# Unused products moved in a perceiver kernel, its context rows loaded in 16 transfers, its exponential table loaded early

## The edit

In the three self-attentions without rotation of keys and queries (level 0, and the mixtures of levels 1 and 2), four of the six unused products between `scores(1)` and `scores(2)` go between `scores(0)` and `scores(1)`. A `Norm` with `onward` issues 18 unused products instead of 10. The self-attention of level 0, which alone has no turned norm, issues 16 at its end. ScalarE computes one exponential of a constant column at the start of each self-attention. The context rows come in 16 transfers (four batches each, 80 and 6 partitions), where they came in two.

```diff
--- before.py
+++ after.py
@@ -34,6 +34,7 @@
 GROUP = BANK // P
 GROUPS = TILES // GROUP
 KCH = 86
+ROWS_AT_ONCE = 4
 KSIZES = (86, 86, 85)
 MASKED = -1e30
 LN_EPS = 1e-5
@@ -407,7 +408,7 @@
     def on_tensor(self, pe):
         nc, PS = self.env.nc, self.env.PS
         if self.busy is not None:
-            stay_busy(self.env, 10, self.busy)
+            stay_busy(self.env, 18 if self.onward else 10, self.busy)
         for i, tiles in enumerate(self.pieces):
             for t in tiles:
                 pe.wait_ge(self.tile_normed, t + 1)
@@ -459,6 +460,7 @@
         q = [env.sb(s, f"q{g}", [P, BANK]) for g in halves]
         kbd = [env.sb(s, f"k_spread{g}", [P, nb, 4, SEQ]) for g in halves]
         kb4 = env.sb(s, "k_bias_spread", [P, 4])
+        first_exp = env.sb(s, "first_exp", [P, 1])
         v = env.v_own
         sc = env.sb(s, "scores", [P, UNITS, 2, GROUP, 4, SEQ])
         probsT = sc[:, :, :, :, :, :].rearrange("p u c t h k -> p u (c t) (h k)")
@@ -613,6 +615,8 @@
                     keys(1)
                     queries(1)
                 scores(0)
+                if not (rope or qk_rope):
+                    stay_busy(env, 4, TURNED[0])
                 scores(1)
                 if rope:
                     pe.wait_ge(S["k_rotated"], 2)
@@ -626,7 +630,7 @@
                     pe.wait_ge(S["qr_ready"], 2)
                     project(KR[1], ("kr", "krs"), kvsrc, 1, "kr_projected")
                     pe.wait_ge(S["kr_ready"], 2)
-                stay_busy(env, 6, TURNED[0])
+                stay_busy(env, 6 if rope or qk_rope else 2, TURNED[0])
                 scores(2)
                 turn(0)
                 scores(3)
@@ -645,6 +649,8 @@
                 project_out(1)
                 if norm.turned is not None:
                     norm.on_tensor(pe)
+                else:
+                    stay_busy(env, 16, 7)
 
             @block.scalar
             def _(act):
@@ -685,6 +691,7 @@
                     nc.scalar.activation(attT[:, g * BANK:(g + 1) * BANK], PS[:, SCORES[g][0], :], ACT.Identity,
                                          bias=w("vb") if biases else 0.0).then_inc(S["attT_ready"], 1)
 
+                nc.scalar.activation(first_exp[:, :], ident[:, 0:1], ACT.Exp)
                 keys(0)
                 if rope or qk_rope:
                     values()
@@ -1143,7 +1150,7 @@
                     pe.wait_ge(S["probsT_ready"], t + 1)
                     if t == 0:
                         pe.wait_ge(S["qb_ready"], 1)
-                        pe.wait_ge(rows_loaded, 2 * LOADED)
+                        pe.wait_ge(rows_loaded, 2 * BATCH // ROWS_AT_ONCE * LOADED)
                     if t >= 2:
                         pe.wait_ge(S["cx_ready"], t - 1)
                     for i in range(3):
@@ -2411,8 +2418,10 @@
                 ctx_rows = env.sb(late, "ctx_rows", [KCH, BATCH, 3, D])
 
                 def load_rows(sp):
-                    for r in (slice(0, 80), slice(80, KCH)):
-                        sp.dma_start(ctx_rows[r, :, :, :], dram["ctx_rows"][r, :, :, :]).then_inc(rows_loaded, 16)
+                    for b in range(0, BATCH, ROWS_AT_ONCE):
+                        for r in (slice(0, 80), slice(80, KCH)):
+                            sp.dma_start(ctx_rows[r, b:b + ROWS_AT_ONCE, :, :],
+                                         dram["ctx_rows"][r, b:b + ROWS_AT_ONCE, :, :]).then_inc(rows_loaded, 16)
 
                 mixture("L2f_", Y, 8, 512, TOKENS // 4, ACT.Relu, 8 ** -0.5, False,
                         lambda t: Norm(env, t, X, zT, onward=(qT, env.w("L3x_q"), env.w("L3x_qb")), busy=2), load_rows)
```

## The computation

```python
# self-attention, in essence, with 16 heads
q, k, v = z @ Wq + bq, z @ Wk + bk, z @ Wv + bv
p = softmax((q @ k.T) * scale)          # 32 x 32 for each batch and head
x = x + (p @ v) @ Wo + bo
z = layernorm(x)
# level 0: an int8 matmul follows; levels 1 and 2: this attention stands inside a mixture of experts
# level 3: cross-attention with the context rows themselves as keys and values
p = softmax(mask((z @ Wq + bq) @ (ctx @ Wk + bk).T * scale))
x = x + p @ (ctx @ Wv + bv)
```

## Where the time went without the edit

| | us |
|---|---|
| time, median of 3 runs | 1408.23 (1408.22 to 1409.44) |
| the profiled execution | 1410.59 |
| its span | 1408.8 |
| TensorE (PE) busy | 1235.7, 88% of the span |
| VectorE (DVE) busy | 715.5, 51% |
| ScalarE (ACT) busy | 486.9, 35% |
| GpSimd (POOL) busy | 131.9, 9% |
| mean granted TensorE clock | 0.936 of full speed |

### One profiled run, no edit

The page is one execution under the profiler, slowest core; times in us unless marked ns, Lnnn a source line. Parts: engine busy times, 40 slices in busy tenths (PEclk is TensorE's granted clock), DMA queues, the critical chain, the costliest instruction groups (busy, mean ns, idle before and its releaser), DMA issues. The chain is left out here.

```text
span 1408.8 us, 42749 instructions
## 1 busy us (share of the span) xinstructions
PE 1235.7 (88%) x18361; PEld 880.5 (62%) x18361; DVE 715.5 (51%) x2152; ACT 486.9 (35%) x1278; POOL 131.9 (9%) x217
## 2 busy tenths in 40 slices
PE   6989877999888899899999999999877799987889
PEld 3767545778645899765555555555455477754556
DVE  3777566888775555523333333333565412256533
ACT  2444434766542233241111111111324143424223
POOL 2222001121100134200000000000000000000000
PEclk8999889999979899999999999999997899988899
DMA  7000000000000222000000000000005011000011
GB/s 281 2 1 2 2 2 1 2 2 2 2 1 1 76 90 75 1 2 3 3 3 3 3 3 3 3 3 3 1 3 122 31 31 45 15 1 1 2 38 37
DMA packets 7992, 31.90 MB, mean 23 GB/s; under 512 B 919, under 2 KB 2967, under 8 KB 7480
## 3 DMA queue, kind: packets, MB, share of 16 engines
q1 hardware_dynamic: 7822, 29.41, 6.8%
HBM read 28.88 MB, written 0.53 MB: 21 GB/s over the span
## 5 line engine op out<-in xcount | busy, mean ns | idle before, releaser
L2080 PE MATMUL banks<-scored_ctxT,h_spread 128*8 128x257 f32 x2048 | 123.6, 381 | 13.6 <-DVE h_spread L2203 13.6
L2092 PE MATMUL banks<-projected_ctx,probsT_spread 128*8 128x128 f32 x4096 | 124.3, 273 | 0.0
L984 ACT ACTIVATE probs<-banks,minus_top 128x257 f32<-128x257 f32 x192 | 89.0, 474 | 78.6 <-DVE minus_top L1017 78.6
L2092 PEld LDWEIGHTS banks<-projected_ctx,probsT_spread 128*8 128x8 f32 x4096 | 102.0, 89 | 19.9 <-DVE probsT_spread L2174 10.7
L1712 DVE SCALAR_TENSOR_TENSOR X<-banks,gate_col,X 128x128 f32<-128x128 f32 x128 | 44.8, 351 | 127.6 <-PE banks L1675 122.4
L1692 ACT ACTIVATE hidden<-banks,expert 128x512 f32<-128x512 f32 x96 | 66.0, 687 | 124.2 <-PE banks L1663 123.8
L2080 PEld LDWEIGHTS banks<-scored_ctxT,h_spread 128*8 128x8 f32 x2048 | 49.7, 89 | 87.0 <-DVE h_spread L2203 40.0
L401 POOL TENSOR_TENSOR rstd<-var_eps,constants 128x4 f32<-128x4 f32 (+3 forms) x29 | 30.4, 1048 | 774.1 <-DVE var_eps L370 774.1
L1675 PEld LDWEIGHTS banks<-expert,hidden 128*128 128x128 f32 x768 | 88.3, 192 | 7.7 <-issue 7.7
L1663 PE MATMUL banks<-zT,expert 128*128 128x512 f32 x192 | 89.1, 615 | 3.3 <-DVE X L1719 3.3
L1675 PE MATMUL banks<-expert,hidden 128*128 128x128 f32 x768 | 88.3, 275 | 0.0
(11 more groups left out here) (339 smaller groups left out, 2255.5 us busy)
## 6 DMA issues: line engine op xcount, KB each, us to landing
expert<-L1f_experts_dram SPq DMA_DIRECT2D x16, 514.0 KB, 3.5
ctxT<-ctxT_dram SPq DMA_DIRECT2D x1, 4112.0 KB, 14.6
expert<-L2f_experts_dram SPq DMA_DIRECT2D x8, 514.0 KB, 3.5
ctx_rows<-ctx_rows_dram SPq DMA_DIRECT2D x1, 3840.0 KB
weights<-weights_dram SPq DMA_DIRECT2D x1, 3809.0 KB, 23.1
expert<-L3f_experts_dram SPq DMA_DIRECT2D x8, 257.0 KB, 2.7
constants<-constants_dram SPq DMA_DIRECT2D x1, 530.0 KB, 5.1
X<-x_dram SPq DMA_DIRECT2D x1, 512.0 KB, 4.3
```

The source lines that it names most:

```text
L984: nc.scalar.activation(probs[k % 2][:, c, 0:KEYS], PS[:, bank_of(k, c), 0:KEYS], ACT.Exp, bias=ntop[k % 2][:, c:c + 1], accum_out=total[k ...
L2080: last = nc.tensor.matmul(PS[32 * j:32 * j + 8, SCORES[x], 0:KEYS], hbd[:, j, HALF * x + i, :], keysT[:, 8 * j + HALF * x + i, :], start=i ...
L2092: last = nc.tensor.matmul(PS[32 * j:32 * j + 8, CTX, 0:D], pT[x][:, c, j, i, :], rows[:, 8 * j + HALF * x + i, c, :], start=x + i + c == 0 ...
```

## Measured

New time over old: 0.9873, so faster.

| | before | after |
|---|---|---|
| time, median, us | 1408.84 (1408.22 to 1416.22, 4 runs) | 1394.69 (1387.52 to 1398.59, 4 runs) |
| ratio after / before | | 0.9873, 95% interval 0.9833 to 0.9913 |
| the profiled execution, us | 1410.59 | 1398.54 |
| its span, us | 1408.8 | 1396.8 |
| its mean granted clock | 0.936 | 0.946 |

The ratio is a gain of 17.9 us, with 12.3 to 23.5 us as the interval. It is not the quotient of the two medians, which differ by 14.2 us.

The account below looks back on a forecast made before the run. Bound taken: a chain between TensorE's score products and VectorE's softmax, moved by waits or falls of TensorE's clock. Terms -3.3 - 1 - 3.4 - 1 + 0.7 = -8.0 us gave 1400.2 us, range 1394 to 1407 us.

Parts of the forecast that it names:

- the joints lie in idle time and cost 0.7 us: Products added at stage ends: mostly in idle time, eight more cost about 0.5 us where TensorE was in time; 0.7 us net loss.
- The moved products: Four products in TensorE's wait hold the clock: 3.4 us less in the first mixture, 1 in first self-attention, 1 in second mixture.
- The 16 transfers: Second mixture's attention: pieces an eighth as long let instructions through sooner, saving 3.3 us of TensorE's 3.7 us stop.
- The early table load: ScalarE's early load of the exponential table in self-attention: hidden behind the moved products' gain, no size of its own.
- The other side: Instructions stay late, the clock falls as before, longer unused runs delay joints 2 to 3 us: 1410.5 us; slower had chance 0.07.

## Looking back

### Why the prediction was wrong on the joints, and near on the rest

The prediction was a gain of 8.0 us; measured were 17.9 us (12.3 to 23.5), and 19.3 us (14.3 to 24.4) when the changed kernel was timed again.

**The main cause.** TensorE spends less time at its low clock level, half of full speed: 133 us on the mean, where it was 178 us. One program's runs show what that is worth: in 28 runs of the kernel before, each us less at the low level went with 0.33 us less of span. At this ratio the 45 us less are 15 of the 19.5 us between the mean spans. That is an estimate, since the ratio is a mean over all stretches: from 199 to 222 us the granted clock rose from 0.72 to 0.94, which is some 10 of the 45 us, and the stretch became no shorter. What the rest of the gain is was not isolated; the attention of the second mixture, 3.2 and 2.8 us shorter in the two profiles of the changed kernel, is part of it. Put alone into the kernel before, each of the three parts saves time: the products added at the ends of stages 8.7 us, the products moved between the score groups 6.5 us, the context rows in 16 transfers 5.1 us. The first had been forecast as a loss of 0.7 us.

**The step that failed: "the joints lie in idle time and cost 0.7 us".** The joints are the products added at the ends of stages: 16 behind the first self-attention, 18 for 10 in the norms with a projection behind them. With them alone the kernel took 8.7 us less (5.5 to 11.9 us; ratio 0.9938, 0.9916 to 0.9961). The whole change without them kept a gain of 9.4 us, against 19.3 us with them. The prediction priced the added products as instructions that delay what stands behind them, and gave no row for the 0.7 us. It did not ask what they do to TensorE's clock. With the joints alone TensorE's mean time at the low level was 151 us, against 178 us in the runs of the kernel before beside them.

**That it is the work, and not the place of later instructions,** was tested. TensorE's stops without a semaphore come ahead of the same product by count, so more products ahead move them to another point of the program, and that could have been the gain. With products of 2 columns in place of 512, the same number in the same places, the kernel before gained nothing that could be measured (ratio 0.9992, 0.9954 to 1.0029), and the whole change with such narrow products was at 0.9925 (0.9896 to 0.9954), as without the joints (0.9933). Each of these intervals overlaps a little with that of the kernel with full products, 0.9916 to 0.9961 and 0.9827 to 0.9899, but both pairs say the same. TensorE's mean time at the low level says it too: 176 us with the narrow products alone, against 181 us in the runs of before beside them; and in the whole change 133 us with full products, 161 us with narrow ones, 158 us without.

**Where in the program the 8.7 us arise stays open.** They do not arise at level 0's joints themselves, where the clock rises and the stretch keeps its length. One way was seen: in an execution of the changed kernel without the joints the granted clock was 0.65 at the first joint and 0.66 some 30 us on, in the next cross-attention, where eight score products took 1.13 us instead of 0.71; from the int8 product to the end of that cross-attention it was 6.4 us longer than in the kernel before. But of the seven profiled executions without full products at level 0's joints only two show this, one the longest and one the second longest of the twelve executions of its kernel, and of the four with them none, which is too few to tell from chance. The profile of before has 0.52 at that joint and no loss behind it, so its rows could not show this one. The Trainium skill says of this in "TensorE: Matmul & The Clock Gate", section "Part 1: The HAM clock gate", that the throttled state is the default and that activity releases it, and that the phase of the monitor makes runs of one kernel differ; the traces agree: in the changed kernel, with the 16 products, the clock was 1.00 at the first joint, and the first 165 us of the changed program, the same code as before, took 2.3 us longer in one of its two profiled executions than before, and 0.1 us longer in the other. In the one profile of the kernel with the joints alone, the largest differences from before lie in stages that are not next to a joint: 3.2 us less in the first mixture's attention, 4.0 us in level 3's self-attention. The two joints of level 0 alone gave a ratio of 0.9974 (0.9945 to 1.0002) and some 20 us less at the low level; the norm behind the LSTM alone 0.9993 (0.9968 to 1.0017). The norm at the end of the second mixture's experts was not tried alone.

**The moved products: mechanism right, the sum near, in part by luck.** Four unused products between the first two score groups, `scores(0)` and `scores(1)`, were to hold the clock and let the next group start sooner. Forecast were 3.4 us in the first mixture's attention, 1 us in the first self-attention and 1 us in the second mixture, 5.4 us together. Alone they gave 6.5 us (ratio 0.9954, 0.9927 to 0.9982). By stage the profile of that run shows 5.6, 3.3 and 0.0 us: two terms too small and one that did not come. The first mixture's attention became 5.2 to 6.1 us shorter in the five profiles that have the moved products. The product groups behind `scores(1)` ran at the high clock as well, and VectorE's softmax, which had waited 2.58 and 1.80 us for them, ran through. The 1 us in the second mixture did not come with the moved products alone, as TensorE's stop there was longer, 5.29 us.

**The 16 transfers: mechanism borne out, the stage's gain smaller.** TensorE's stop in the second mixture, 3.70 us ahead of a score product with no semaphore to wait for, was taken for instructions that come late behind large transfers; 3.3 us of it were to go. Alone the 16 transfers gave 5.1 us (ratio 0.9964, 0.9938 to 0.9989), with an interval that holds 3.3. But the stop fell to 1.60 us in that run and the attention became 2.5 us shorter, so where the rest of the 5.1 us lies is not shown. In two profiles of the whole change the stop was 1.17 and 1.69 us, with a second one of 0.59 and 1.96 us behind it; the attention was 3.2 and 2.8 us shorter, where 4.3 us had been forecast. The records of the trace support late instructions: in the eleven profiles TensorE stops 29 times for over 0.5 us without a semaphore, and each time it goes on 1.25 to 1.80 us after a packet of 16 KB on the instruction queue has landed, of which there are only 134 in an execution. They also show a likely reason: before, the rows came in 86 packets of 49,152 bytes, 3.7 us each by the median and up to 6.3; after in 688 packets of 6,144 bytes, 0.4 us each. The Trainium skill says in "DMA: Bandwidth & Descriptors", section "Queues, rings and completion order", that a DMA engine goes round the queues by whole packets; the shorter stops behind shorter packets agree with that.

**The early table load** was forecast as hidden, and nothing speaks against it: with the moved products and no early load the transposes of the first mixture wait 0.73 us for the exponential, but the attention is within 0.3 us as short as in the first profile of the whole change. The early load was not tried alone.

**The other side.** Forecast as the strongest way to a slower kernel was that stops stay, the clock falls as before, and longer runs of products delay the joints by 2 to 3 us. The delay is there once, 0.29 us at the end of the second mixture's experts in each profile with the longer run. Stops stay in part, as said above; the clock did not fall as before.

### What to carry to other kernels

Where a stage ends in a wait of TensorE for another engine, price unused work there also by TensorE's time at the low clock in the whole program, not only by the idle time it fills. Work that nothing reads was worth 8.7 us here, and the test is to put products of the same number and almost no columns in its place. Less time at the low clock is no gain by itself: where TensorE waits for others, some 10 us less of it left the stretch as long as it was. A single profile shows one draw of the clock; compare the mean granted clock over all runs, and the lengths of stages over several profiles, before a term is set to zero. A large load with one long row for each partition stood beside long stops of TensorE here; cut into rows an eighth as long, it moved the same bytes and the stops became shorter.

### What the runs showed of the hardware

- TensorE's stops without a semaphore are tied to the place in its stream of instructions. With 0, 8, 24 and 32 products more ahead of it, the stop in the third score group of the second mixture, `scores(2)`, came after 40, 32, 16 and 8 of the 64 products. Its length differs: with the long packets on their way the longest stop there is 3.08 to 5.29 us in six kernels (in the two with 32 products more it comes later, ahead of weighted sums, and the one after 8 products is 0.34 us long or does not show), with the short ones 0.72 to 2.85 us in five profiles (in three of these a second stop of 0.59 to 1.96 us follows).
- The trace has 134 packets on the instruction queue, 16 KB each, before and after. All 29 stops of over 0.5 us without a semaphore, in eleven profiles, end 1.25 to 1.80 us after one of them has landed.
- A lower granted clock can cost nothing: from 199 to 222 us the granted clock was 0.72 before and 0.95 with level 0's joints, and the stretch had the same length within 0.1 us.
- The same program on the same chip spread over 1403.35 to 1420.05 us in 28 runs, and its time at the low clock over 157 to 204 us.
